# Reordering a projection stage over three chunks in flight, and fewer weights ahead of the first expert rows

### Which function is being tuned?

```python
# layer 0, experts: only the two chosen experts of each row are computed by the kernel
topv, topi = jax.lax.top_k(probs, K)
h = jax.nn.relu(jnp.einsum('bsd,dh->bsh', x, W1[e]) + b1[e])
y = y + we[..., e:e + 1] * (jnp.einsum('bsh,hd->bsd', h, W2[e]) + b2[e])
...
# layer 1: the end of the linear attention, then the norm and the projections
out = q_kv / denom                      # per head, 16 heads of 16
x = x + ga * (out @ wo.T + bo)
h = _layernorm(x, axis=-1) * (1 + cb) + sb
h = _rms(h, n1_w)
q = _rms(heads(wq), qn_w)               # heads(w) = h @ w.T, split in 16 heads
k = _rms(heads(wk), kn_w)
v = heads(wv)
scores = jnp.einsum('bhqd,bhkd->bhqk', q, k) * HD ** (-0.5)   # causal softmax follows
```

### Which lines change?

1. SyncE issues the weights of two blocks, not five, ahead of the wait for the scatters; those of blocks 2 to 4 follow each behind its block's rows.
2. TensorE: the output product of `new` and the transpose of the shifts stand ahead of the second query-key product of `mid`; the third and fourth query-key products each wait for their own bank alone.
3. GpSimd computes the reciprocal root of the row norm at the end of the step, ahead of the head norms' sums, and no longer at the start of the next one. ScalarE takes the head norms' root after it has scaled the rows.
4. ScalarE: the high part and the squares of q stand ahead of the copy of the shifts and of the second raw copy.

```diff
@@ SyncE, layer 0
-                for n in range(WR):
+                for n in range(2):
                     e = sp.value_load(s["table"][0:1, 0, n:n + 1], min_val=0, max_val=E0 - 1)
                     sp.dma_start(ex_w1[:, n], w1_d[e]).then_inc(ex_w1_loaded[n], 16)
                     sp.dma_start(ex_w2[:, n], w2_d[e]).then_inc(ex_w2_loaded[n], 16)
...
                         sp.dma_start(ex_xt[:, i], xs[at]).then_inc(ex_x_loaded[i], 16)
-                        if m >= 0:
+                        if n >= 2:
                             sp.dma_start(ex_w1[:, i], w1_d[e]).then_inc(ex_w1_loaded[i], 16)
                             sp.dma_start(ex_w2[:, i], w2_d[e]).then_inc(ex_w2_loaded[i], 16)
@@ GpSimd
-                    if live(mid):
-                        g.wait_ge(ssq_ready, mid + 1)
-                        nc.gpsimd.tensor_scalar(rms[:], ssq[:], 1.0 / D, RMS_EPS, ALU.mult, ALU.add).then_inc(rms_sum, 1)
-                        g.wait_ge(rms_sum, mid + 1)
-                        nc.gpsimd.tensor_tensor(rms[:], rms[:], halfneg[:], ALU.pow).then_inc(rms_ready, 1)
...
                         nc.gpsimd.tensor_tensor(rstd[:], rstd[:], halfneg[:], ALU.pow).then_inc(rstd_ready, 1)
+                    if live(new):
+                        g.wait_ge(ssq_ready, new + 1)
+                        nc.gpsimd.tensor_scalar(rms[:], ssq[:], 1.0 / D, RMS_EPS, ALU.mult, ALU.add).then_inc(rms_sum, 1)
+                        g.wait_ge(rms_sum, new + 1)
+                        nc.gpsimd.tensor_tensor(rms[:], rms[:], halfneg[:], ALU.pow).then_inc(rms_ready, 1)
                     if live(mid):
                         g.wait_ge(headsq_ready, 2 * mid + 2)
@@ TensorE
                         project(mid, 0, 0)
-                        project(mid, 1, 1)
                     if live(new):
                         pe.wait_ge(oT_ready, 2 * new + 2)
-                    if live(last_c):
-                        pe.wait_ge(shift_ready, last_c + 1)
-                        nc.tensor.transpose(ps[:, 7, 0:P], shift[:].rearrange("p t h k -> p (t h k)"), s["ident"][:]).then_inc(st_done, 1)
                     if live(new):
                         for t in range(TILES):
...
                             if t % 2:
                                 last.then_inc(out_done, 1)
+                    if live(last_c):
+                        pe.wait_ge(shift_ready, last_c + 1)
+                        nc.tensor.transpose(ps[:, 7, 0:P], shift[:].rearrange("p t h k -> p (t h k)"), s["ident"][:]).then_inc(st_done, 1)
+                    if live(mid):
+                        project(mid, 1, 1)
...
-                        pe.wait_ge(raw_ready, 4 * mid + 2)
-                        pe.wait_ge(square_done, 4 * mid + 2)
-                        project(mid, 2, 0)
-                        project(mid, 3, 1)
+                        for t in (2, 3):
+                            pe.wait_ge(raw_ready, 4 * mid + t - 1)
+                            pe.wait_ge(square_done, 4 * mid + t - 1)
+                            project(mid, t, t - 2)
@@ ScalarE
                         last.then_inc(xn_ready, 1)
+                    if live(old):
+                        act.wait_ge(headv_ready, old + 1)
+                        nc.scalar.activation(headr[:], headr[:], ACT.Sqrt).then_inc(headr_sqrt, 1)
...
-                    if live(last_c):
-                        act.wait_ge(st_done, last_c + 1)
-                        if last_c:
-                            act.wait_ge(s_stored, 64 * last_c)
-                        nc.scalar.activation(shiftT[:], ps[:, 7, 0:P], ACT.Copy).then_inc(st_read, 1)
-                    if live(mid):
-                        keep_raw(mid, 1)
                     if live(old):
                         act.wait_ge(weighed, old + 1)
...
                         nc.scalar.activation(qsq[:], qk[:, :, 0:D], ACT.Square).then_inc(qsq_ready, 1)
+                        if live(last_c):
+                            act.wait_ge(st_done, last_c + 1)
+                            if last_c:
+                                act.wait_ge(s_stored, 64 * last_c)
+                            nc.scalar.activation(shiftT[:], ps[:, 7, 0:P], ACT.Copy).then_inc(st_read, 1)
+                        if live(mid):
+                            keep_raw(mid, 1)
...
                     if live(mid):
+                        if not live(old):
+                            keep_raw(mid, 1)
                         keep_raw(mid, 2)
...
                         last.then_inc(ssq_ready, 1)
-                    if live(mid):
+                    if step == NC:
                         act.wait_ge(headv_ready, mid + 1)
                         nc.scalar.activation(headr[:], headr[:], ACT.Sqrt).then_inc(headr_sqrt, 1)
-                    if step == NC:
                         act.wait_ge(qn_ready, old + 1)
```

### Where does the old version spend its time?

The page is one execution under the profiler, slowest core; times in us unless marked ns, Lnnn a source line. Parts: engine busy times, 40 slices in busy tenths (PEclk is TensorE's granted clock), DMA queues, the critical chain, the costliest instruction groups (busy, mean ns, idle before and its releaser), DMA issues.

```text
span 2587.2 us, 36298 instructions
## 1 busy us (share of the span) xinstructions
PE 2432.6 (94%) x13912; PEld 1474.6 (57%) x13912; DVE 920.6 (36%) x2014; ACT 1498.9 (58%) x2160; POOL 416.1 (16%) x442
## 2 busy tenths in 40 slices
PE   7997699997978879999999999999999999999999
PEld 5786588874556642222222222222236888888888
DVE  4777222226658862111210121021133333334332
ACT  2331122213446679999999999999994332332331
POOL 1245200007334421001000100010010000000000
PEclk9998799998989989999999999999999999999999
DMA  9922666643112353111411221011003000000000
GB/s 386 392 86 96 226 234 230 233 152 95 38 44 107 109 139 94 46 45 38 108 46 42 66 80 30 18 45 57 7 5 151 25 25 8 18 25 25 25 9 9
DMA packets 110848, 233.79 MB, mean 90 GB/s; under 512 B 17332, under 2 KB 55988, under 8 KB 107844
## 3 DMA queue, kind: packets, MB, share of 16 engines
q1 hardware_dynamic: 102228, 179.03, 21.5%
q10 hardware_dynamic: 2304, 35.65, 3.2%
q0 software_dynamic: 6144, 16.79, 2.0%
HBM read 133.89 MB, written 97.58 MB: 89 GB/s over the span
## 4 chain that ended last, share of the span: by engine, by line
PE 35%; ACT 25%; issue 7%; DVE 4%; POOL 2%; DVEq 0%; ACTq 0%; POOLq 0%
ACT pq_prob L1883 24%; PE pq_ps L1755 6%; PE pq_ps L1738 5%; PE pq_ps L1740 5%; PE pq_ps L1739 5%; PE pq_ps L1653 4%; PE pq_ps L1635 3%; PE pq_ps L1511 1%; POOL pq_prob L1487 1%; PE pq_ps L1557 1%; PE pq_ps L1713 1%; PE pq_ps L1764 1%; DVE pq_headsq L2011 0%; PE pq_ps L1580 0%; DVE pq_xh L1997 0%
## 5 line engine op out<-in xcount | busy, mean ns | idle before, releaser
L1883 ACT ACTIVATE pq_prob<-pq_ps 128x1024 f32<-128x1024 f32 (+3 forms) x1152 | 987.0, 1116 | 31.4 <-PE pq_ps L1635 25.5
L1653 PE MATMUL pq_ps<-pq_prob,s_vx 128*17 128x512 f32 (+3 forms) x4608 | 568.9, 566 | 11.6 <-POOL pq_prob L1487 9.5
L1635 PEld LDWEIGHTS pq_ps<-pq_qst,pq_kst 50*128 50x128 f32 x2304 | 207.8, 184 | 568.3 <-ACT pq_prob L1883 523.7
L1635 PE MATMUL pq_ps<-pq_qst,pq_kst 50*128 50x512 f32 (+3 forms) x2304 | 491.6, 466 | 17.0 <-ACT pq_prob L1883 13.2
L1487 POOL TENSOR_SCALAR_AFFINE_SELECT pq_prob<-pq_prob 128x512 f32<-128x512 f32 x128 | 86.6, 677 | 888.8 <-ACT pq_prob L1883 888.8
L2049 DVE RECIPROCAL pq_out_n<-pq_den 128x512 f32<-128x512 f32 x32 | 107.3, 3353 | 267.4 <-DMA pq_den<-den 267.3
L2043 DVE COPY pq_o_sb<-pq_ps 128x512 f32<-128x512 f32 x32 | 22.0, 687 | 506.5 <-PE pq_ps L1653 506.2
L1653 PEld LDWEIGHTS pq_ps<-pq_prob,s_vx 128*17 128x17 f32 x4608 | 76.5, 95 | 158.7 <-issue 127.2
L688 ACT ACTIVATE l_ex_hid<-l_ps,l_ex_w 128x256 f32<-128x256 f32 x78 | 32.8, 471 | 211.4 <-PE l_ps L561 211.4
L1915 ACT ACTIVATE f_ha<-pq_ps 128x512 f32<-128x512 f32 x96 | 57.4, 598 | 158.1 <-PE pq_ps L1740 157.9
L561 PE MATMUL l_ps<-l_ex_xT,l_ex_w 128*128 128x256 f32 x624 | 141.8, 380 | 0.3 <-ACT l_ex_xT L682 0.3
(11 more groups left out here) (327 smaller groups left out, 3611.6 us busy)
## 6 DMA issues: line engine op xcount, KB each, us to landing
xs<-l_zeros ACTq DMA_DIRECT2D x16, 2176.0 KB, 21.0
l_ex_w<-w2s SPq DMA_DIRECT2D x39, 640.0 KB, 5.7
l_ex_w<-in_w SPq DMA_DIRECT2D x39, 514.0 KB, 3.7
l_ex_xt<-xs SPq DMA_DIRECT2D x39, 256.0 KB, 2.7
xs<-l_ex_y SPq DMA_DIRECT2D x39, 256.0 KB, 2.2
kT<-pq_turned SPq DMA_DIRECT2D x8, 1024.0 KB, 4.2
qT<-pq_turned SPq DMA_DIRECT2D x8, 1024.0 KB, 4.2
pq_kst<-kT SPq DMA_DIRECT2D x64, 128.0 KB, 2.9
```

The costliest lines, as they stand in the source:

```text
L1635: last = nc.tensor.matmul(ps[:, 2 * pair_of[m] + a, q0:], kst[g % 2][64 * a:64 * a + 50, pair, kc * CH + j * P:kc * CH + (j + 1) * P], qst ...
L1653: last = nc.tensor.matmul(ps[32 * h:32 * h + VW, 6 + u % 2, q0:], vx[:, kc, j, (g * GH + h) * VW:(g * GH + h + 1) * VW], prob[:, n % RING, ...
L1883: nc.scalar.activation(prob[:, n % RING, 2 * pair:2 * pair + 2, q0:], ps[:, 2 * pair_of[m]:2 * pair_of[m] + 2, q0:], ACT.Exp).then_inc(exp ...
```

### What were the times without the change?

| what | us |
|---|---|
| time, median of 3 runs | 2590.32 (2588.01 to 2593.62) |
| the profiled execution's own time | 2588.89 |
| its span | 2587.2 |
| busy: TensorE, ScalarE, VectorE, GpSimd | 2432.6, 1498.9, 920.6, 416.1 |
| experts of layer 0, first to last turned block | 286.6 to 557.8 |
| one steady step of the projections (832.15 to 857.70) | 25.55 |
| busy in that step: TensorE, VectorE, ScalarE, GpSimd | 22.21, 21.98, 17.77, 12.03 |
| busy in the next step (857.70 to 883.30): TensorE, VectorE, ScalarE, GpSimd | 22.08, 20.58, 16.47, 11.98 |
| last step (908.80 to 934.00) | 25.20 |

### What happened to the run time?

The edit hardly moved the run time (-0.36%).

| | us |
|---|---|
| kernel before, median of 15 runs | 2588.87 (2586.30 to 2593.62) |
| changed kernel, median of 15 runs | 2579.64 (2575.91 to 2588.55) |
| ratio, 95% interval | 0.9964 (0.9957 to 0.9970) |
| span of the profiled executions, before and after | 2587.2, 2574.8 |

What follows compares the result with a forecast made beforehand. The prediction took the projection steps as bound by VectorE and the experts' start by the first rows' arrival. Its terms, 6 + 3 - 2 = 7 us less, gave 2583 us, range 2577 to 2589.

Steps and rivals of the forecast that it cites:

- Start of the experts: First expert rows: scatters done and load issued near 278 us, landed near 281; about 6 us less, all on the path.
- from there on TensorE runs without a gap: Experts, once the first rows land: TensorE multiplies without idle time, so the whole 6 us counts on the path.
- The steps of the projections: Projection steps of 25.6 us: VectorE's wait for the output product goes, about 0.5 us a step, 3 us in all.
- The row scale: Projections: computing it earlier frees TensorE, which then waits for VectorE anyway; no gain counted.
- The copy of the shifts behind GpSimd: Projections: key transposes wait for a copy behind two ScalarE passes, about 1 us a step, mostly slack; last step loses 2.

### Why was the prediction right, and where its sizes were off?

The forecast was 2583 us, 7 us less, from three terms: 6 at the start of the experts, 3 in the projections, 2 back in the last step. The kernel took 2579.64, 9.2 us less, within the range of 2577 to 2589. No term had the wrong sign. But the first was 1 to 2 us too large, and the projections, 1 us net in the sum (3 less 2), gave 4 to 5. The two errors partly cancelled, and that much of the closeness is luck.

**Main cause.** Two causes that are independent and of like size. With fewer weights ahead of the first expert rows alone, the kernel took 2583.95 us (5.0 less by the medians). With the projections' part alone it took 2583.50 (5.4 less by the medians, 3.9 by the ratio over all runs). The ratios of the two, 0.9979 and 0.9985, multiply to the 0.9964 of the whole. Within the projections it is the new order of the lists of TensorE and ScalarE. With that order alone, and the row scale (GpSimd's reciprocal root of the row norm, and ScalarE's root for the heads) where it was, the kernel took 2584.71 us; with the row scale moved and the old order it took 2588.51, beside 2588.91 of the kernel before. The trace of a long step points at one piece of the order, the output product ahead of the second query-key product. The pieces of the order were not run one by one.

**Start of the experts: forecast 6 us, measured 4 to 5.** The forecast was that three blocks' weights fewer let the scatters and the first rows land earlier, and the mechanism held. The DMA engines were busy with the weights of five blocks, 5.8 MB, and the last scatters and the first rows went through the same engines. With two blocks ahead the engines' busy share was 0.13 in the 3 us before the rows' load, where it had been full, and the first transpose ran 7.9 to 8.1 us after the last scatter's issue, not 13.2, a gain of 5.1 to 5.3. The forecast's own instants, 286.6 and 281 us, are 5.6 apart, and it rounded them to 6. The Trainium skill's page "DMA: Bandwidth & Descriptors", section "Issuing engines are not separate DMA queues", says that transfers issued by different engines run on the same 16 DMA engines and interleave. The trace agrees: GpSimd's scatters and SyncE's loads shared the 379 to 424 GB/s of that stretch, and the rows' load took 5.9 us there and 2.9 with fewer weights under way. The step that was missed is what came behind: "from there on TensorE runs without a gap". In the changed kernel the clock stayed at half until about 284.7 us, 5.8 after the first transpose, and before until about 290, 3.4 after it. The first block's upward product took 5.31 us instead of 4.23, and the second block's rows came 0.4 us late, which cost 0.1 (0.7 late and 0.5 lost with the loads changed alone). Up to the first product of the projections 1.4 of the 5.3 us were given back in the changed kernel and 0.7 of the 5.1 with the loads changed alone.

**The steps of the projections: forecast 3 us, 4.8 to 4.9 in the profiles.** The forecast was that VectorE bounds the steps, that its waits for ScalarE's rounding and for GpSimd's root stay, and that its wait for the output product, 1.9 us in four steps, goes: half a microsecond a step, 3 us in all. In the four steady steps (3 to 6) that held in size as well as in kind. Steps of 24.98 or 24.99 us occur in all six profiled kernels, the waits for ScalarE and GpSimd did not move (8.8 to 8.6 us and 5.3 to 5.3 in four steps), and the four steps together became 2.1 to 2.3 us shorter. What the forecast did not look for is where the wait comes from. Before, the steps alternate between 24.99 and 26.20 us. In the long ones TensorE's granted clock is at half for 3.4 us, from shortly before or at the transposes of the normalised output, and the output product, behind two slowed products, makes VectorE wait. With the new order such a stretch costs 0.1 to 0.2 us instead of 1.2 to 1.4, since one product fewer stands in front.

The term that was mis-sized is that of the two steps ahead, in which the pipeline fills. At half a microsecond each they would give 1 us; between kernels with the same first loads they gave 2.4 to 2.6 (55.6 us before, 52.9 with either form of the new order; 54.2 with the changed loads alone, 51.8 with the whole change). There VectorE's wait for the output product was 8.7 us and became 6.3 to 6.5, and its wait for the row transposes, which the forecast did not count, went from 8.1 to 6.4 or 6.5. Which piece of the order shortens that second wait was not tried. Between the kernel before and the changed one the two steps differ by 3.8 us, but 1.4 of that stands also between two kernels that differ in the loads alone.

**The row scale: nothing alone.** The forecast gave the earlier row scale nothing, because TensorE, freed by it, "then waits for VectorE anyway". That held in the steady steps: the row scale with the old order cut TensorE's idle time ahead of the row transposes from between 2.6 and 2.75 us to 1.9, the next idle time grew by as much, and the time did not move by a measurable amount.

**The copy of the shifts behind GpSimd: forecast 1 us a step, mostly slack, and 2 us in the last step; measured 1.0 to 1.2 us in the last step.** The wait came as forecast. TensorE waits 1.0 us for the copied shifts in three of four steady steps without lengthening them. In the last step there is no slack (timelines before, then after):

```profile
916.04 6.37 PE L1511 MATMUL pq_ps<-pq_wqkv,pq_hT 128*128 128x512 f32 x8 [0.93 <-DVE pq_hT L1955]
...
923.30 1.94 PE L1568 MATMUL pq_ps<-s_ident,pq_halves 128*128 128x128 f32 x16 [0.78 <-DVE pq_halves L1973]
```

```profile
902.87 3.45 PE L1511 MATMUL pq_ps<-pq_wqkv,pq_hT 128*128 128x512 f32 x4 [0.94 <-DVE pq_hT L1960]
...
911.12 1.94 PE L1569 MATMUL pq_ps<-s_ident,pq_halves 128*128 128x128 f32 x16 [2.97 <-ACT pq_shiftT L1843]
```

From the last chunk's first query-key product to the transposes of its keys it is 7.1 to 7.3 us in the three profiles with the old order and 8.2 to 8.3 in the three with the new one; from there the scores follow after 10.5 us in all six. So the term was nearly twice too large. The longer stretch from VectorE's last multiply to the scores (45.06 us before, 45.47 after) does not show it so well, because the place of the half-speed clock shifts it: in the changed kernel the row transposes of the last step ran at full speed, in 1.06 us, and before at half, in 1.94. With the changed loads alone the same stretch took 46.12 us, since it begins with a long step there. With the row scale and the old order it took 44.04, with the new order and the old loads 46.35 with or without the row scale: the row scale may give about 1 us there that the new order does not keep. That is read from one profile each, and the medians can't confirm pieces this small.

**What stays open.** In the steady part the half-speed stretches come some 51 us apart with the old order (812 and 863 us; 813 and 864 with the row scale alone; 781, 832 and 883 with the loads changed alone) and some 75 us apart with the new one (752, 827 and 902 us; 784 and 859 in the two runs with five blocks' weights). The new order is what all three kernels with the rarer stretches share, but why it spaces them so was not settled. It matters little: over steps 3 to 6 the changed kernel has one such stretch and gained 2.3 us, and the two with five blocks' weights have two and gained 2.1 and 2.3. Open too is how much of the gain each piece of the new order gives.

### What carries over to other kernels?

A prefetch that fills all buffers ahead of the first operand can delay the very transfer that the next stage waits for (here by 5 us): issue only what is needed to start, and the rest behind the first rows. When equal steps of a loop alternate in length, compare a long one with a short one, clock included, before averaging the wait over them; and on an engine whose speed varies, put the product that the bounding engine waits for ahead of those with slack. A step's length is measured on the engine that bounds it.

### What did the runs show of the hardware that was not expected?

TensorE's granted clock fell to half for 3.4 us in the middle of a stage in which its idle time was never long: in the kernel with the row scale alone the longest in a steady step was 1.9 us, busy time was 21.5 us in a step of 24.99 and 23.1 in one of 26.41, and the clock fell in every second step all the same. The Trainium skill's page "TensorE: Matmul & The Clock Gate", section "What's actually happening", gives the engine two speeds, 1.2 and 2.4 GHz. The trace agrees: a one-microsecond stretch is granted 0.50 or 1.00 except where a change falls inside it.

The way back to full speed after a long idle time also differs between executions of the same stage: 3.4 us after the first transpose in the kernel before, 5.8 us in the changed one, although TensorE had been idle for less time (15.7 against 21.2 us).
